# A state-space block ahead of a mixture of experts on eight cores: moved instructions before the experts, and C's rows kept in memory eight times

## The chip, the cores and the metric

The kernel runs on the 8 cores of one Trainium2 chip. Every core computes 128 of the 1,024 rows (4 sequences of 256 positions) on its own, with no traffic to another core. The metric is the device time in microseconds (us) of the slowest core. Three runs of the kernel before had a median of 84.54 us (84.31 to 84.95).

## The reference, cut to what matters

Two residual blocks. The first is a selective state-space scan over a context `ctx` (width 128) whose output is gated by the normalised input; the second is a mixture of eight experts and one shared expert.

```python
def _ssm_forward(hidden_states, z, ...):            # hidden_states = ctx, z = layernorm(x)
    x = einsum('ed,bld->bel', in_proj_w, hidden_states)
    u = silu(causal_conv4(x) + conv_b)              # 256 channels
    x_dbl = einsum('ke,bel->bkl', x_proj_w, u)
    dt_lo, Bm, Cm = x_dbl[:, :8], x_dbl[:, 8:24], x_dbl[:, 24:]
    delta = softplus(dt_proj_w @ dt_lo + dt_proj_b)
    A = -exp(A_log)                                 # 256 x 16
    state = state * exp(delta * A) + delta * u * B  # for each position, 16 states a channel
    y = sum_n(state * C) + D * u
    return y * silu(z)
x = x + ssm(...)
xn = layernorm(x)
out = swiglu(xn, shared) + sum_e w_e * swiglu(xn, expert e)   # top 2 of 8, softmax weights
return x + out
```

## The kernel before, in words

The program is written engine by engine, and each engine executes its list in order; semaphores join them. Nothing is scheduled by a planner: the order of the lines is the order of the work. TensorE is PE in the profile, VectorE DVE, ScalarE ACT, GpSimd POOL, and SyncE (SP) issues all DMAs.

**Start.** PE runs eight fillers (`keep_warm(8)`, helper line L320) while the first parameters (`par`) come in, then the input projection (L327). ACT and DVE make the convolution (L592, L790) and `u2` (L795). PE then computes the step sizes and B (`add_step`, L354), turns `u2` to position-major form (`turn_u`, L347) and computes C's rows (L370). DVE makes `du_t` for each channel half (`step_u`, L815) and then copies C's rows to SBUF (`c_rows`, L884).

**C to all partitions.** C is 16 rows of 128 positions on 16 partitions, and every one of the 128 partitions needs all of it. SP writes `c_rows` to a small DRAM tensor `c_wire` (L295), waits for it, and reads it back in four DMAs, one for each group of four states (L299), into `c_all`; every partition reads the same 2 KB. Semaphores `c_in[0..3]` tell when each group is there. Ahead of these DMAs SP has issued three weight matrices (two of the shared expert, `w_whole`, and `w_raw0`), and right behind them it issues the next seven (L310).

**The scan.** There are eight units, `UNITS = (channel half k, group g of four states)`. For unit u: ACT makes four decays, `exp(delta*A)` (L616, two or three buffers ahead: it waits for scan u-3); PE makes the drives into PSUM (`drives`, L398, 8 matmul records a unit, waits for scan u-2) by multiplying `du_t` with diagonals of B (`diag_b`, made by POOL in L724 and, for group 1, by DVE in L825); DVE scans 1,024 columns (L835; the first and last unit in two halves, L858); POOL multiplies the state by C (`parts`, L740, needs `c_in[g]`); PE adds the four states (`add_states`, L420). `RING = 3` states: scan u waits for part u-2.

**Beside the scan.** ACT also rounds weight matrices to their high part (`split_hi`, L574, `w_hi`), and a table `HI_IN_UNIT` says after which unit: one after unit 3 and one after unit 6. Together with `HI_FIRST = 5` this leaves three that ACT makes after the scan, behind a table load (L586). POOL computes the root of the gate's variance (`z_root`, five tiny instructions L711 to L719) between part 1 and part 2; ACT needs it for `z` (L644) after unit 5. ACT copies the last half group of C to PSUM after unit 4 (L639, waits `c_in[3]`).

**To the experts.** PE turns z and its gate (L444), ACT scales the result (`gate_t`, L651), DVE forms the gated output and the mean (L852, L906, L910), PE centres and turns it (L450, L455), ACT copies it (`xc_t`, L658), and PE starts on the shared expert (L486).

**The experts.** Each has three matrices. A matrix is used as a high and a low part (`w_hi`, `w_lo`): ACT makes the high part, POOL the low part (L731) or, for five matrices, DVE (L995, L997). The ring `w_raw` has 8 buffers. The number of high parts that ACT has made by expert i is a table (`highs_by`), so one that is not made before the experts is made in the first pass of the loop.

Of the kernel before, what the change touches and what calls it, by code (L numbers as in the profile page):

```python
# [5 lines left out]
F32 = mybir.dt.float32  # L6
F32R = mybir.dt.float32r
BF16 = mybir.dt.bfloat16
ALU = mybir.AluOpType
# [3 lines left out]
P = 128  # L13
# [3 lines left out]
OWN = 128  # L17
# [4 lines left out]
NS = 16  # L22
# [8 lines left out]
NG = 4  # L31
GROUPS = NS // NG
# [11 lines left out]
AHEAD = 6  # L44
PLAIN_DOWNS = (1, 3)
RING = 3
PARTS = 4
FIRST_MATS = 3
assert IC * H == MAT and WIN == L and BLOCKS == 2
# [34 lines left out]
    return sum(d not in PLAIN_DOWNS for d in range(i + 1))  # L84


HI_IN_UNIT = [0, 0, 0, 1, 0, 0, 1, 0]
HI_FIRST = 5


C_CTX = 0
# [17 lines left out]
def build(nc, xz, xo, params, dt_w, weights, c_wire, out):  # L109
    with ExitStack() as stack:  # L110
# [40 lines left out]
        c_rows = sb("c_rows", [NS, OWN])  # L151
        c_all = sb("c_all", [P, NS, OWN])
# [53 lines left out]
        ps_xdbl = bank[0]  # L206
# [25 lines left out]
        c_sent = sem("c_sent")  # L232
        c_in = [sem(f"c_in{g}") for g in range(GROUPS)]
# [13 lines left out]
        xdbl_done, ut_done = sem("xdbl_done"), sem("ut_done")  # L247
# [35 lines left out]
        @block.sync  # L283
        def _(sp):
            sp.dma_start(par[:, 0:C_FIRST], params[:, 0:C_FIRST]).then_inc(par_in, 16)
            sp.wait_ge(dtw_zeroed, 1)
            sp.dma_start(dtw[0:DR, :], dt_w).then_inc(dtw_in, 16)
            sp.dma_start(par[:, C_FIRST:], params[:, C_FIRST:]).then_inc(par2_in, 16)
            sp.dma_start(xo_sb[:, :], xo).then_inc(xo_in, 16)
            sp.dma_start(xz_sb[:, :, :], xz.rearrange("(k p) h -> p k h", p=P)).then_inc(xz_in, 16)  # L290
            for at, n in enumerate(FETCH):
                i, m = ORDER[n]
                if at == FIRST_MATS:
                    sp.wait_ge(c_rows_done, 1)
                    sp.dma_start(c_wire, c_rows[:, :]).then_inc(c_sent, 16)  # L295
                    sp.wait_ge(c_sent, 16)
                    for g in range(GROUPS):
                        some = slice(g * NG, (g + 1) * NG)
                        sp.dma_start(c_all[:, some, :], c_wire[some, :].unsqueeze(0).to_broadcast([P, NG, OWN])).then_inc(c_in[g], 16)  # L299
                if n in WHOLE:  # L300
                    sp.dma_start(w_whole[m][:, :], weights[EXPERTS[i], m]).then_inc(whole_in[m], 16)
                    continue
                if n in PLAIN:
                    sp.wait_ge(drive_done, len(UNITS))
                    sp.dma_start(w_down[PLAIN[n]], weights[EXPERTS[i], m]).then_inc(down_in[PLAIN[n]], 16)
                    continue
                j = TURN[n]
                if j >= RAW:
                    wait_low(sp, j - RAW)
                sp.dma_start(w_raw[j % RAW][:, :], weights[EXPERTS[i], m]).then_inc(w_in[j % RAW], 16)  # L310
            sp.wait_ge(result_done, 1)
            sp.dma_start(out, result[:, :]).then_inc(out_stored, 16)
            sp.wait_ge(out_stored, 16)

        @block.tensor
        def _(pe):
            def keep_warm(count, bank_of=ps_filler, cols=I):

                for _ in range(count):
                    nc.tensor.matmul(bank_of[:, 0:cols], filler[:, 0:P], filler[:, 0:cols], start=True, stop=True)  # L320

            keep_warm(8)


            pe.wait_ge(par_in, 16)
# [18 lines left out]
            def turn_u(k):  # L344

                for b in range(BLOCKS):
                    mm = nc.tensor.transpose(ps_ut[k][:, b, :], u2[:, k, b * P:(b + 1) * P], ident)  # L347
                mm.then_inc(ut_done, 1)
# [14 lines left out]
            add_step(0, 1).then_inc(dtp_done, 1)  # L363
            add_step(1, 0)
            add_step(1, 1).then_inc(dtp_done, 1)
            turn_u(0)
            turn_u(1)
            pe.wait_ge(par2_in, 16)
            for k in range(KH):
                mm = nc.tensor.matmul(ps_xdbl[0:NS, 0:OWN], xp_w[:, k, 0:NS], u2[:, k, OWN:], start=(k == 0), stop=(k == KH - 1))  # L370
            mm.then_inc(xdbl_done, 1)

            def turn_delta(k):

# [314 lines left out]
        def _(pool):  # L689
# [16 lines left out]
            def z_root():  # L706

                y, v, c, r = rstd[:, 0:KH], neg_half_v[:, 0:KH], nr[:, 0:KH], root[:, 0:KH]
                pool.wait_ge(vneg_done, 1)
                pool.wait_ge(rstd_done, 1)  # L710
                nc.gpsimd.tensor_tensor(c, y, v, ALU.mult).then_inc(zn_link, 1)  # L711
                pool.wait_ge(zn_link, 1)
                nc.gpsimd.tensor_tensor(c, c, y, ALU.mult).then_inc(zn_link, 1)
                pool.wait_ge(zn_link, 2)
                nc.gpsimd.tensor_scalar(c, c, 1.5, None, ALU.add).then_inc(zn_link, 1)
                pool.wait_ge(zn_link, 3)
                nc.gpsimd.tensor_tensor(r, c, y, ALU.mult).then_inc(root_done, 1)
                pool.wait_ge(root_done, 1)
                nc.gpsimd.tensor_tensor(shift[:, :], neg_mean[:, :], r, ALU.mult).then_inc(shift_done, 1)  # L719

            def b_diagonals(first, some):

                for b in range(BLOCKS):
                    ins = nc.gpsimd.tensor_tensor(diag_b[:, b, first:first + some, :],  # L724
                                                  ident.unsqueeze(1).to_broadcast([P, some, P]),
                                                  b_t[:, b, first:first + some].unsqueeze(2).to_broadcast([P, some, P]), ALU.mult)
                return ins
# [6 lines left out]
            def parts(u):  # L734
                k, g = UNITS[u]
                pool.wait_ge(c_in[g], 16)
                pool.wait_ge(scan_done, u + 1)
                if u >= PARTS:
                    pool.wait_ge(y_done, u - PARTS + 1)
                nc.gpsimd.tensor_tensor(part[u % PARTS][:, :, :], state[u % RING][:, :, OWN:],  # L740
                                        c_all[:, g * NG:(g + 1) * NG, :], ALU.mult).then_inc(part_done, 1)
# [17 lines left out]
            b_diagonals(NG // 2, NG // 2).then_inc(diag_b_done, 1)  # L759
            for g in range(2, GROUPS):  # L760
                b_diagonals(g * NG, NG).then_inc(diag_b_done, 1)
            parts(0)
            parts(1)
            z_root()
            parts(2)
            parts(3)
            gate_of_z()
# [8 lines left out]
        def _(dve):  # L776
# [35 lines left out]
            def step_u(k):  # L812
                dve.wait_ge(ut_done, k + 1)
                dve.wait_ge(delta_done, k + 1)
                nc.vector.scalar_tensor_tensor(out=du_t[:, k, :, :], in0=ps_ut[k], scalar=0.5,  # L815
                                               in1=delta_t[:, k, :, :], op0=ALU.mult, op1=ALU.mult).then_inc(du_done, 1)
# [54 lines left out]
            def last_scan():  # L871
# [6 lines left out]
                dve.wait_ge(decay_done, u + 1)  # L878
                half_scan(u, 1).then_inc(scan_done, 1)

            step_u(0)
            step_u(1)
            dve.wait_ge(xdbl_done, 1)
            nc.vector.tensor_scalar(c_rows[:, :], ps_xdbl[0:NS, 0:OWN], 0.5, None, ALU.mult).then_inc(c_rows_done, 1)  # L884
            unit1_diagonals()
            dve.wait_ge(zeros_set, 1)
            early_scan()
# [177 lines left out]
```

## Time and profile before

| | |
|---|---|
| runs | 84.54 us median (84.31 to 84.95) |
| profiled execution, its own time | 84.5 us |
| its span, slowest core (4) | 82.7 us |
| spans of cores 0 to 7 | 81.7, 82.3, 81.4, 82.2, 82.7, 82.0, 81.8, 81.8 us |
| busy on core 4 | PE 76.7, PEld 61.4, DVE 61.6, ACT 60.2, POOL 62.4 us |
| granted clock, mean | 1.00 on every core |

The profile is one execution, shown on its slowest core unless a core is named. The time of an execution is 1.8 us above its slowest span. In a row of a timeline the first number is the start in us from the start of the core's span, the second the length of the (merged) stretch in us, xN the number of instructions, and in brackets the idle time of the engine before it with the instruction that ended it. Starts can be compared between cores only as stretches, since each core's clock begins with its own first instruction.

### The profile page before, as it was taken

The page shows a single profiled execution, that of the slowest core. Times are in us where ns is not written, and L with a number is a line of the kernel's source. Part 1 is how long each engine was busy: PE and PEld are TensorE (multiplying, and loading weights), DVE is VectorE, ACT ScalarE, POOL GpSimd, SP SyncE. Part 2 cuts the span into 40 slices and gives each one's busy share as a digit, 9 for nine tenths or more (in the row PEclk, how much of TensorE's full clock was granted, in tenths as well). Part 3 has the DMA queues.
Part 4 walks back from the last instruction along what each step waited for, and adds up shares of the span by engine and source line. Part 5 has one row for each costly group of instructions (what it writes and reads, how often), then busy time and mean ns, then how long its engine had stood idle before and what let it go on. Part 6 is the DMA issues. An engine that isn't in the chain of part 4 may idle for free.

```text
span 82.7 us, 1300 instructions; the slowest of 8 cores (81.4 to 82.7 us)
## 1 busy us (share of the span) xinstructions
PE 76.7 (93%) x416; PEld 61.4 (74%) x416; DVE 61.6 (74%) x110; ACT 60.2 (73%) x105; POOL 62.4 (75%) x54
## 2 busy tenths in 40 slices
PE   6999799989969999879999999999999999999970
PEld 2386688868766798545578888889888897989960
DVE  0019969999978899936788649998899972999420
ACT  6046889999989987997678997748883798832200
POOL 5006079926289979999999999999999899995000
PEclk9999999999999999999999999999999999999999
DMA  1698860289999998977876784752989994000001
GB/s 9 159 241 209 281 254 6 49 126 105 342 415 374 259 353 301 343 267 188 214 230 220 226 194 188 222 230 85 384 172 297 349 329 166 0 0 0 0 0 63
DMA packets 5366, 16.23 MB, mean 196 GB/s; under 512 B 600, under 2 KB 1256, under 8 KB 5360
## 3 DMA queue, kind: packets, MB, share of 16 engines
q1 hardware_dynamic: 5360, 16.16, 65.5%
q8 instruction: 3, 0.05, 0.3%
q14 instruction: 3, 0.02, 0.1%
HBM read 16.02 MB, written 0.14 MB: 195 GB/s over the span
## 4 chain that ended last, share of the span: by engine, by line
PE 65%; POOL 12%; ACT 9%; issue 7%; DVE 4%; POOLq 0%; ACTq 0%
PE bank L506 14%; PE drives L506 13%; PE drives L549 12%; POOL diag_b L724 7%; PE bank L520 5%; POOL part L740 5%; PE drives L398 4%; PE drives L320 4%; PE drives L528 4%; ACT w_hi L574 4%; DVE conv L790 3%; ACT L586 3%; PE drives L486 2%; PE bank L486 2%; PE bank L420 1%
## 5 line engine op out<-in xcount | busy, mean ns | idle before, releaser
L731 POOL TENSOR_TENSOR w_lo<-w_raw,w_hi 128x1024 fp32r<-128x1024 f32 x18 | 42.5, 2397 | 0.3 <-ACT w_hi L574 0.3
L574 ACT CAST w_hi<-w_raw 128x1024 fp32r<-128x1024 f32 x23 | 23.6, 1049 | 0.0
L398 PE MATMUL drives<-diag_b,du_t 128*128 128x256 f32 x64 | 15.2, 383 | 0.2 <-issue 0.2
L835 DVE TENSOR_TENSOR_SCAN state<-decay,drives 128x1024 f32<-128x1024 f32 x6 | 13.6, 2282 | 1.0 <-POOL part L740 0.8
L398 PEld LDWEIGHTS drives<-diag_b,du_t 128*128 128x128 f32 x64 | 11.5, 190 | 2.4 <-issue 0.9
L616 ACT ACTIVATE decay<-bank,a_neg 128x255 f32<-128x255 f32 x32 | 12.3, 483 | 0.0
L740 POOL TENSOR_TENSOR part<-state,c_all 128x512 f32<-128x512 f32 x7 | 8.8, 1276 | 4.4 <-DMA c_all<-c_wire 3.8
L672 ACT ACTIVATE decay<-drives,half_scale 128x512 f32<-128x512 f32 x9 | 6.2, 690 | 7.2 <-PE drives L506 6.8
L975 DVE SCALAR_TENSOR_TENSOR decay<-decay,drives 128x512 f32<-128x512 f32 x9 | 6.1, 682 | 3.6 <-ACT decay L672 3.6
L724 POOL TENSOR_TENSOR diag_b<-par,b_t 128x256 f32<-128x256 f32 (+1 forms) x8 | 6.3, 826 | 2.9 <-ACT b_t L604 2.9
L995 DVE COPY drives<-w_hi 128x512 f32<-128x512 f32 x10 | 6.9, 692 | 2.0 <-ACT w_hi L574 1.8
L586 ACT ACT_TABLE_LOAD x6 | 7.7, 1283 | 0.8 <-PEq L1057 0.7
L997 DVE TENSOR_TENSOR w_lo<-w_raw,drives 128x512 fp32r<-128x512 f32 x10 | 6.9, 687 | 0.3
L790 DVE SCALAR_TENSOR_TENSOR conv<-drives,par,conv 128x256 f32<-128x256 f32 x6 | 2.6, 480 | 6.0 <-ACT conv L592 5.9
L984 DVE SCALAR_TENSOR_TENSOR state<-decay,wts,bank 128x512 f32<-128x512 f32 x9 | 6.7, 748 | 0.4
L682 ACT CAST hid_hi<-bank 128x512 fp32r<-128x512 f32 x7 | 4.1, 587 | 3.5 <-PE bank L520 3.5
L320 PE MATMUL drives<-const-bfloat16-1.0 128*128 128x512 bf16 (+1 forms) x14 | 5.4, 510 | 1.3 <-PEq L1057 0.8
L506 PE MATMUL drives<-w_hi,xc_hi 128*128 128x512 f32 x16 | 5.9, 447 | 0.0
L420 PE MATMUL bank<-par,part 128*128 128x128 f32 x32 | 5.0, 279 | 0.9 <-POOL part L740 0.8
L1003 DVE TENSOR_TENSOR hid_lo<-bank,hid_hi 128x512 fp32r<-128x512 f32 x7 | 4.8, 685 | 1.3 <-ACT hid_hi L682 1.2
L420 PEld LDWEIGHTS bank<-par,part 128*128 128x128 f32 x32 | 3.6, 140 | 2.6 <-POOL part L740 2.1
L520 PE MATMUL bank<-par,state 128*128 128x128 f32 x36 | 5.4, 272 | 0.0
(130 smaller groups left out, 140.1 us busy)
## 6 DMA issues: line engine op xcount, KB each, us to landing
w_raw<-weights SPq DMA_DIRECT2D x23, 512.0 KB, 8.4
w_whole<-weights SPq DMA_DIRECT2D x2, 512.0 KB, 7.5
c_all<-c_wire SPq DMA_DIRECT2D x4, 256.0 KB, 7.9
diag_b<-weights SPq DMA_DIRECT2D x2, 512.0 KB, 6.6
par<-params SPq DMA_DIRECT2D x1, 262.5 KB, 3.0
xz_sb<-xz SPq DMA_DIRECT2D x1, 256.0 KB, 4.7
xo_sb<-xo SPq DMA_DIRECT2D x1, 128.0 KB, 4.3
out<-result SPq DMA_DIRECT2D x1, 128.0 KB, 1.7
```

The lines of the kernel that those rows point to most:

```text
L398: mm = nc.tensor.matmul(to[:, :, b, :], du_t[:, k, b, :], diag_b[:, b, first:first + some, :], start=(b == 0), stop=True, skip_group_check ...
L420: mm = nc.tensor.matmul(ps_y[k][:, 0:P], part[u % PARTS][:, n, :], ident, start=False, stop=(g == GROUPS - 1 and n == NG - 1), is_transpos ...
L506: mm = nc.tensor.matmul(out_bank, x[:, k, :], w[s][:, k * I:(k + 1) * I], start=(t == 0), stop=(t == len(todo) - 1))
L520: mm = nc.tensor.transpose(ps_hid[i % 2][:, c * P:(c + 1) * P], hid[i % 2][:, c * P:(c + 1) * P], ident)
L549: mm = nc.tensor.matmul(ps_out, h[i % 2][:, c, :], w[s][:, c * H:(c + 1) * H], start=(i == 0 and a == 0 and c == 0), stop=(i == STEPS - 1 ...
L574: nc.scalar.copy(w_hi[j % SPLIT][:, :], w_raw[j % RAW][:, :]).then_inc(w_hi_done, 1)
L586: act.preload_act_table_set(name)
L616: ins = nc.scalar.activation(decay[u % RING][:, n, 1:], ps_delta[k][:, 1:WIN], ACT.Exp, scale=a_neg[:, c:c + 1])
L724: ins = nc.gpsimd.tensor_tensor(diag_b[:, b, first:first + some, :], ident.unsqueeze(1).to_broadcast([P, some, P]), b_t[:, b, first:first ...
L731: return nc.gpsimd.tensor_tensor(w_lo[j % SPLIT][:, :], w_raw[j % RAW][:, :], w_hi[j % SPLIT][:, :].bitcast(F32), ALU.subtract)
L740: nc.gpsimd.tensor_tensor(part[u % PARTS][:, :, :], state[u % RING][:, :, OWN:], c_all[:, g * NG:(g + 1) * NG, :], ALU.mult).then_inc(part ...
L835: nc.vector.tensor_tensor_scan(state[u % RING][:, :, :].rearrange("p n t -> p (n t)"), decay[u % RING][:, :, :].rearrange("p n t -> p (n t ...
```

## The change

Six edits:

1. The constants `HI_IN_UNIT` and `HI_FIRST`: the high parts made beside the scan move from after units 3 and 6 to after units 6 and 7; before the experts four are made in all and not five, and the fifth moves into the expert loop's first pass.
2. Seven fillers at the start and not eight.
3. On PE the matmuls of C's rows stand ahead of the turning of `u2`; on DVE the copy `c_rows` stands ahead of `step_u(0)` and `step_u(1)`.
4. On POOL `z_root` stands ahead of part 0.
5. `c_wire` holds eight copies of C's rows (64 KB and not 8 KB); the write repeats the source rows, and in each read every 16 partitions read a copy of their own.
6. SP waits for all four reads of C before it issues the next seven weight matrices.

```diff
-HI_IN_UNIT = [0, 0, 0, 1, 0, 0, 1, 0]
-HI_FIRST = 5
+HI_IN_UNIT = [0, 0, 0, 0, 0, 0, 1, 1]
+HI_FIRST = 4
...
-                    sp.dma_start(c_wire, c_rows[:, :]).then_inc(c_sent, 16)
+                    sp.dma_start(c_wire.rearrange("r n t -> n r t"), c_rows[:, :].unsqueeze(1).to_broadcast([NS, COPIES, OWN])).then_inc(c_sent, 16)
                     sp.wait_ge(c_sent, 16)
                     for g in range(GROUPS):
                         some = slice(g * NG, (g + 1) * NG)
-                        sp.dma_start(c_all[:, some, :], c_wire[some, :].unsqueeze(0).to_broadcast([P, NG, OWN])).then_inc(c_in[g], 16)
+                        sp.dma_start(c_all[:, some, :], c_wire[:, some, :].unsqueeze(1).to_broadcast([COPIES, P // COPIES, NG, OWN])).then_inc(c_in[g], 16)
+                    for g in range(GROUPS):
+                        sp.wait_ge(c_in[g], 16)
...
-            keep_warm(8)
+            keep_warm(7)
...
             add_step(1, 1).then_inc(dtp_done, 1)
+            pe.wait_ge(par2_in, 16)
+            for k in range(KH):
+                mm = nc.tensor.matmul(ps_xdbl[0:NS, 0:OWN], xp_w[:, k, 0:NS], u2[:, k, OWN:], start=(k == 0), stop=(k == KH - 1))
+            mm.then_inc(xdbl_done, 1)
             turn_u(0)
             turn_u(1)
-            pe.wait_ge(par2_in, 16)
...
+            z_root()
             parts(0)
             parts(1)
-            z_root()
             parts(2)
...
+            dve.wait_ge(xdbl_done, 1)
+            nc.vector.tensor_scalar(c_rows[:, :], ps_xdbl[0:NS, 0:OWN], 0.5, None, ALU.mult).then_inc(c_rows_done, 1)
             step_u(0)
             step_u(1)
-            dve.wait_ge(xdbl_done, 1)
...
-    args.append(nc.dram_tensor("c_wire", (NS, OWN), F32, kind="Internal").ap())
+    args.append(nc.dram_tensor("c_wire", (COPIES, NS, OWN), F32, kind="Internal").ap())
```

How the order moves is shown at three places. The changed file is three lines longer from the top part on, so L574 there is L577, and so on.

ScalarE from the decays of unit 3 to the copy of C after unit 4, before:

```order
L616 ACTIVATE decay<-bank,a_neg 128x255 [waits scan_done,turned_done]
L616 ACTIVATE decay<-bank,a_neg 128x255 x3
L574 CAST w_hi<-w_raw 128x1024 [waits w_in0]
L586 ACT_TABLE_LOAD
L616 ACTIVATE decay<-bank,a_neg 128x255 [waits scan_done,turned_done]
L616 ACTIVATE decay<-bank,a_neg 128x255 x3
L639 COPY bank<-c_all 128x256 [waits c_in3]
```

and of the change:

```order
L619 ACTIVATE decay<-bank,a_neg 128x255 [waits scan_done,turned_done]
L619 ACTIVATE decay<-bank,a_neg 128x255 x3
L589 ACT_TABLE_LOAD
L619 ACTIVATE decay<-bank,a_neg 128x255 [waits scan_done,turned_done]
L619 ACTIVATE decay<-bank,a_neg 128x255 x3
L642 COPY bank<-c_all 128x256 [waits c_in3]
```

The cast `w_hi` that stood between the decays of unit 3 and the table load is gone from there.

ScalarE from the decays of unit 6 to `xc_t`, the operand of the experts, before:

```order
L616 ACTIVATE decay<-bank,a_neg 128x255 [waits scan_done,turned_done]
L616 ACTIVATE decay<-bank,a_neg 128x255 x3
L574 CAST w_hi<-w_raw 128x1024 [waits w_in1]
L616 ACTIVATE decay<-bank,a_neg 128x255 [waits scan_done,turned_done]
L616 ACTIVATE decay<-bank,a_neg 128x255 x3
L649 ACTIVATE result,xo_sum<-xo_sb 128x256 [waits xo_in]
L651 ACTIVATE gate_t<-bank 128x256 [waits gt_done]
L586 ACT_TABLE_LOAD
L574 CAST w_hi<-w_raw 128x1024 [waits w_in2]
L574 CAST w_hi<-w_raw 128x1024 [waits w_in3]
L574 CAST w_hi<-w_raw 128x1024 [waits w_in4]
L658 COPY xc_t<-drives 128x128 [waits xct_done] x2
```

and of the change:

```order
L619 ACTIVATE decay<-bank,a_neg 128x255 [waits scan_done,turned_done]
L619 ACTIVATE decay<-bank,a_neg 128x255 x3
L577 CAST w_hi<-w_raw 128x1024 [waits w_in0]
L619 ACTIVATE decay<-bank,a_neg 128x255 [waits scan_done,turned_done]
L619 ACTIVATE decay<-bank,a_neg 128x255 x3
L577 CAST w_hi<-w_raw 128x1024 [waits w_in1]
L652 ACTIVATE result,xo_sum<-xo_sb 128x256 [waits xo_in]
L654 ACTIVATE gate_t<-bank 128x256 [waits gt_done]
L589 ACT_TABLE_LOAD
L577 CAST w_hi<-w_raw 128x1024 [waits w_in2]
L577 CAST w_hi<-w_raw 128x1024 [waits w_in3]
L661 COPY xc_t<-drives 128x128 [waits xct_done] x2
```

There are now two casts beside the scan here, after unit 6 and after unit 7, and two, not three, between the table load and `xc_t`; the fifth matrix (`w_in4`) is in the expert loop.

TensorE between the step sizes (`step_map`) and the first turned `delta_t`, before:

```order
L354 MATMUL bank<-step_map,u 128x144
L354 MATMUL bank<-step_map,u 128x128 x4
L347 MATMUL drives<-par,u 128x128 x2
L347 MATMUL bank<-par,u 128x128 x2
L370 MATMUL drives<-u,par 16x128 [waits par2_in]
L370 MATMUL drives<-u,par 16x128
L378 MATMUL bank<-par,delta_t 128x128 [waits b_t_done,delta_done]
```

and of the change:

```order
L357 MATMUL bank<-step_map,u 128x144
L357 MATMUL bank<-step_map,u 128x128 x4
L371 MATMUL drives<-u,par 16x128 [waits par2_in]
L371 MATMUL drives<-u,par 16x128
L350 MATMUL drives<-par,u 128x128 x2
L350 MATMUL bank<-par,u 128x128 x2
L381 MATMUL bank<-par,delta_t 128x128 [waits b_t_done,delta_done]
```

The two matmuls of C's rows (16x128) now come ahead of the four that turn `u2`; everything behind starts after the same work as before.

## Rows read from the trace of the kernel before

**Rows 1.** The cores: span and mean granted TensorE clock of each.

```profile
core 3: 82.2 us, clock 1.000
core 4: 82.7 us, clock 1.000
```

**Rows 2.** The chain that ended last, core 4: start us, us, what.

```profile
36.41 1.10 PE drives L486 x2
...
80.16 0.42 DVE result L1009
```

**Rows 3.** Timeline of core 4: start us, us, engine, line, operation.

```profile
18.95 1.28 POOL L740 TENSOR_TENSOR part<-state,c_all 128x512 f32<-128x512 f32 x1 [1.85 <-DMA c_all<-c_wire]
...
22.18 1.26 POOL L740 TENSOR_TENSOR part<-state,c_all 128x512 f32<-128x512 f32 x1 [1.95 <-DMA c_all<-c_wire]
...
24.68 2.51 POOL L740 TENSOR_TENSOR part<-state,c_all 128x512 f32<-128x512 f32 x2
```

**Rows 4.** Timeline of core 3, VectorE, 12 to 37 us.

```profile
13.90 2.33 DVE L858 TENSOR_TENSOR_SCAN state<-decay,drives 128x512 f32<-128x512 f32 x2
16.15 6.71 DVE L835 TENSOR_TENSOR_SCAN state<-decay,drives 128x1024 f32<-128x1024 f32 x3
23.24 6.73 DVE L835 TENSOR_TENSOR_SCAN state<-decay,drives 128x1024 f32<-128x1024 f32 x3 [0.38 <-ACT decay L616]
29.89 2.31 DVE L858 TENSOR_TENSOR_SCAN state<-decay,drives 128x512 f32<-128x512 f32 x2
```

**Rows 5.** Timeline of core 3, ScalarE, 12 to 37 us.

```profile
19.13 1.09 ACT L574 CAST w_hi<-w_raw 128x1024 fp32r<-128x1024 f32 x1
...
21.54 1.57 ACT L616 ACTIVATE decay<-bank,a_neg 128x255 f32<-128x255 f32 x4
22.98 0.40 ACT L639 COPY bank<-c_all 128x256 f32<-128x256 f32 x1
...
30.90 0.39 ACT L651 ACTIVATE gate_t<-bank 128x256 f32<-128x256 f32 x1 [0.57 <-PE bank L444]
...
32.60 2.94 ACT L574 CAST w_hi<-w_raw 128x1024 fp32r<-128x1024 f32 x3
```

**Rows 6.** Timeline of core 3, TensorE, 27 to 37 us.

```profile
27.80 1.97 PE L398 MATMUL drives<-diag_b,du_t 128*128 128x256 f32 x8 [0.21 <-issue]
...
34.08 0.38 PE L455 MATMUL drives<-par,mean_down 128*128 128x128 f32 x2
...
35.84 1.10 PE L486 MATMUL drives<-w_whole,xc_t 128*128 128x512 f32 x2 [0.83 <-ACT xc_t L658]
```

**Rows 7.** Timeline of core 4, ScalarE, the tanh of expert 1.

```profile
41.96 0.69 ACT L672 ACTIVATE decay<-drives,half_scale 128x512 f32<-128x512 f32 x1 [1.35 <-PE drives L506]
```

**Rows 8.** Timeline of core 4, 11 to 14 us, the first units.

```profile
11.58 0.61 PE L370 MATMUL drives<-u,par 128*16 128x128 f32 x4
...
12.22 0.28 DVE L884 TENSOR_SCALAR c_rows<-drives 16x128 f32<-16x128 f32 x1
...
12.43 1.33 DVE L825 SCALAR_TENSOR_TENSOR diag_b<-bank,par 128x512 f32<-128x512 f32 x2
```

**Rows 9.** DMA issues of core 4: count, KB each, us to landing.

```profile
c_all<-c_wire SPq DMA_DIRECT2D x4, 256.0 KB, 7.9
...
c_wire<-c_rows SPq DMA_DIRECT2D x1, 8.0 KB, 1.4
```

**Rows 10.** DMA issues of core 2 between 12 and 24 us.

```profile
c_all<-c_wire SPq DMA_DIRECT2D x4, 256.0 KB, 3.8
```

**Rows 11.** Windows of core 4: stretch, us, granted clock, DMA share, GB/s.

```profile
21.50:23.50 2.00, 1.00 1.01 402
```

**Rows 12.** Timeline of core 3, 0 to 9.2 us, start of the kernel.

```profile
0.76 3.57 PE L320 MATMUL drives<-const-bfloat16-1.0 128*128 128x512 bf16 x8 [0.76 <-PEq L1057]
...
3.73 1.60 PEld L327 LDWEIGHTS drives<-par 128*128 128x128 f32 x4 [0.30 <-DMA par<-params]
4.12 1.80 PE L327 MATMUL drives<-par 128*128 128x259 f32 x4
```

More of the change, by code:

```diff
@@ L46 @@
 RING = 3
+COPIES = 8
 PARTS = 4
@@ L365, in _ @@
             add_step(1, 1).then_inc(dtp_done, 1)
-            turn_u(0)
-            turn_u(1)
             pe.wait_ge(par2_in, 16)
@@ L371, in _ @@
             mm.then_inc(xdbl_done, 1)
+            turn_u(0)
+            turn_u(1)
             def turn_delta(k):
@@ L879, in last_scan @@
                 half_scan(u, 1).then_inc(scan_done, 1)
+            dve.wait_ge(xdbl_done, 1)
+            nc.vector.tensor_scalar(c_rows[:, :], ps_xdbl[0:NS, 0:OWN], 0.5, None, ALU.mult).then_inc(c_rows_done, 1)
             step_u(0)
             step_u(1)
-            dve.wait_ge(xdbl_done, 1)
-            nc.vector.tensor_scalar(c_rows[:, :], ps_xdbl[0:NS, 0:OWN], 0.5, None, ALU.mult).then_inc(c_rows_done, 1)
             unit1_diagonals()
```

## The prediction

> **What bounds the kernel now.** I read the cores first [rows 1]: the slowest, core 4, takes 82.7 us, and core 3, at the same granted clock, 82.2. The execution took 84.5 us, 1.8 more than the slowest span; the runs shown have a median of 84.54, so sums made against the profiled execution carry over to the median.
>
> Next the chain of waits [rows 2]. From 36.41 us on it is TensorE alone, up to the last add on VectorE at 80.16: 43.75 us of matmuls for the experts. No wait on a weight, a cast or a DMA stands in it. The change touches nothing that these matmuls do, so the question is when TensorE can start at its line L486: 36.41 on core 4, 35.84 on core 3 [rows 6].
>
> Then the stretch ahead, engine by engine. On core 4 GpSimd twice sits idle for C: 1.85 us before part 0 and 1.95 before part 1 [rows 3]. Since scan u needs part u-2, these waits reach VectorE. Core 3 shows the same stretch with that wait nearly hidden: its scans start at 13.90, its last unit at 29.89, 15.99 later, and the only gap is 0.38 us before unit 4, where VectorE waits for the decays [rows 4]. Those decays are late because ScalarE did a cast of 1.09 us at 19.13 and a table load in front of them [rows 5]: they end at 21.54 + 1.57 = 23.11, and the scan starts at 23.24. So two things hold the scans: C on some cores (core 4: 0.5 us of span over core 3), one cast on all.
>
> After the scan ScalarE is the limit: `gate_t` at 30.90 (it waited for TensorE), a table load, three casts from 32.60 to 35.54 [rows 5], then the copy `xc_t`, and TensorE starts at 35.84, 0.30 after the casts' end [rows 6]. The matmuls that make its input end their first half at 34.08 + 0.38 = 34.46, over 1 us before the casts end. That is the largest stall that the change attacks.
>
> **The change part by part**, on core 3's clock.
>
> *Casts.* The cast after unit 3 goes. The decays of unit 4 end 1.09 earlier, at 22.02, and unit 4 can start when unit 3 ends: 16.15 + 6.71 = 22.86, a gain of 0.38 [rows 4, 5]. What is late next is TensorE: a unit's drives take 1.97 [rows 6] plus the adding of a part, about the 2.24 of a scan (6.71 / 3), so it keeps up but lends nothing. The cast that comes after unit 7 puts 1.09 between the last decays and `gate_t`; ScalarE is 1.09 ahead through the cast that went, so it still waits for TensorE there, and the new cast costs nothing. Behind the table load two casts stand and not three: 2.94 x 2/3 = 1.96, a gain of 0.98. The one left over goes into the expert loop's first pass: ScalarE was idle for 1.35 us before the tanh of expert 1 [rows 7], and a cast is 1.09 at most, so it is covered, with 0.26 to spare. Without that cover the tanh would slip by what is lacking, up to 1.09. POOL takes this matrix as its fifth and has four others to work on before it.
>
> *C's rows ahead of the turning of u2.* On TensorE 0.61 us [rows 8] moves ahead of four short turns: C is ready about 0.55 earlier, and `c_rows`, which stood behind both `step_u`, starts about 0.57 us ahead of 12.22, so SP writes C that much earlier. The price: both `du_t` come later by about 0.55 on TensorE's side. VectorE had `c_rows` (0.28, its successor 0.21 later) behind them, which now lies in front in idle time, so the diagonals of unit 1 start near 12.76, 0.34 after 12.43. They end at 13.76 on core 4 [rows 8], the first scan started 0.15 later because its decays were later, so 0.2 of the 0.34 shows. TensorE's drives of unit 0 lose some 0.1, beside that. Cost 0.2 (0 to 0.4).
>
> *z_root ahead of part 0.* From the end of part 1 (22.18 + 1.26 = 23.44) to 24.68 it takes 1.24 us [rows 3]. POOL's diagonals ended at 18.95 - 1.85 = 17.10, so part 0 may start at 18.34, before it did on core 4, and ends at 19.6; the scan of unit 3 needs it at 16.15 + 2 x 2.24 = 20.6. Part 1 ends 1.28 later, at 20.9, and is needed at 22.9. So it is free, and the gate's scale comes earlier, which only shortens ScalarE's path.
>
> *Eight copies, and the wait on SP.* The write grows from 16 to 128 pieces of 512 bytes: 1.4 us to landing before [rows 9]; between 0 and 0.5 more, I take 0.2. So the reads are issued 0.1 to 0.5 us earlier than before. They took 7.9 us to landing on core 4 [rows 9] and 3.8 on core 2 [rows 10], the same DMAs at the same place, so the price depends on who else reads. Now no weight lies behind them. Bounds for the whole 1.05 MB: at the 402 GB/s that core 4's DMAs reach with weights [rows 11] 2.6 us; at the other end core 4's 7.9, doubled if fewer engines carry it, 15.8. I take 5 to 6 us behind a first 1.5 to 2, so all of C is in at about 21. Deadlines: part 0 by 19.5, unit 4's copy on ScalarE, which needs the last group, at 22.98 - 1.09 = 21.9; but in the old trace a copy at 22.98 [rows 5] goes with a last unit at 29.89 and one cast between, so up to about 22.8 nothing is lost, and beyond it each us costs one.
>
> The read's outermost dimension is now the 8 copies, where it was 128 partitions. The Trainium skill (DMA: Bandwidth & Descriptors, Rules for kernel authors) says that an outermost dimension of c below 16, such as a leading broadcast of c copies, confines a DMA to at most c of the 16 engines. By that rule the full-rate 2.6 us become 5.2 (an estimate from that page's rule and the window's rate), and the slower case below is the rule at its dearest; the rows here show no such DMA.
>
> The weights behind C: seven matrices of 0.52 MB. At 402 GB/s one takes 1.3. If SP issues them at 21, the first is there near 24.5 and the seventh near 32; the cast after unit 7 wants the first of them, about 2 us before `gate_t` at 30.7, so near 28.7; the next two are wanted from 32.4 on, the rest in the experts. Hidden, with 4 us to spare. Nothing else is queued behind SP's wait until the drives are done.
>
> *Seven fillers.* Eight take from 0.76 to 4.12, 0.42 each, which for 512 columns is the 1.2 GHz level. `par` landed at 3.73 [rows 12], so the first real matmul can start near 3.9. Gain 0.2, less what the lower clock takes back of it: 0.15 (0 to 0.25).
>
> *Sum.* The last scan: -0.38 + 0.2 = -0.18, so `gate_t` and what follows shift by that: casts from 32.42, two of them, to 34.38; TensorE's input at 34.28 + a copy; start at 34.38 + 0.30 and a little for two waits of equal age = 34.75. That is 1.09 before core 3's 35.84, and 1.66 before core 4's 36.41, as its wait for C is gone. Slowest core: 82.2 - 1.09 - 0.15 = 80.95, with the 1.8 outside the span 82.8 us. Against 84.5 that is 1.7 us or 2.0% less.
>
> **The rivals.**
>
> *Half of it: C stays a bound.* The waits for C shrink but the last group comes only at 23.5 to 24.5 (on core 4 even the second was waited for until 22.18 [rows 3]). Then 0.7 to 1.7 us over 22.8 are paid and only the casts' 0.98 and the filler are kept: 83.5 to 84.5, middle 84.0. For it: 7.9 us on core 4 against 3.8 on core 2 show how far these reads can stretch. Against: much of that stretch lay in the shared queue with weights, which now wait.
>
> *Slower: the reads run on half of the engines, and copies don't speed them.* The mechanism is one: 8 copies outermost, 8 engines, each packet as slow as on core 4. Place: ScalarE's copy after unit 4. Price: 15.8 us from an issue near 15 put the last group at 30.8, 8 us past 22.8: 90.8; at one and a half times the old length, 11.9, it is 26.9 and 82.8 + 4.1 = 86.9, which I take for this case. It decides against the change from 25.4 us on. For it: the leading 8 of the source. Against: core 2 shows 3.8 us for the same bytes, and on core 4 weights of the same queue lay among the packets, which they no longer do; doubled, 3.8 is 7.6, which still ends before 22.8.
>
> *The clock.* With seven fillers a gap opens ahead of the first matmul, and TensorE stays longer at its lower level. If it did through unit 0, C's 0.61 and one unit's 1.97 double: +2.6, 85.4. Against: the gap is 0.2 us.
>
> *The copies do nothing.* If all that helps is that the weights wait, the time is the same 82.8: it needs only C by 22.8.
>
> **How the numbers follow.** A measurement of this kernel tells about 1% from no change: below 83.7 is faster, above 85.4 slower. Forecast case, including the copies that do nothing: 0.72, all faster, its own range 82.3 to 83.5. C stays a bound: 0.18, of which a third lies below 83.7. Slower through the engines: 0.06. Clock: 0.04, half of it above 85.4. So faster 0.78, same 0.14, slower 0.08. The range for 8 in 10 takes the forecast's lower end and half of the C case: 82.2 to 84.1.
>
> **What would show it.** In the changed profile: POOL's parts 0 and 1 no longer end a wait for `c_all`; last half group in before 22.8; scans of units 1 to 7 without a gap, the last unit starting 15.6 us after the first; two casts between the table load and `xc_t`, TensorE's L486 (now L489) near 34.7; 43.7 us from there to the end. I am wrong if ScalarE's copy of C waits beyond 23, if the w_raw of the cast after unit 7 is waited for, or if the chain leaves TensorE inside the experts.

## The result and the profile after

The kernel before had a median of 84.75 us (84.31 to 84.98) beside the change's 87.13 us (86.49 to 87.29): a ratio of 1.026, 95% interval [1.0202, 1.0319]. The change is slower. A ratio, here and below, leaves out executions that ran slow as a whole (one half of the chip at a lower clock, or over 1.5% above the fastest of the same kernel), and can so differ a little from the quotient of the medians. The profiled execution took 87.29 us, 1.8 more than its slowest span, as before.

Three cores of the changed kernel, with span and mean granted TensorE clock; the clock of the five others is 1.000.

```profile
core 2: 81.7 us, clock 1.000
core 3: 85.5 us, clock 0.979
...
core 5: 84.6 us, clock 0.999
```

Before, all eight lay between 81.4 and 82.7 us. Now they fall into two groups, and the trace's records of DMA completions show what divides them: the end of C's last group on each core, beside its span.

| core | 0 | 1 | 2 | 3 | 4 | 5 | 6 | 7 |
|---|---|---|---|---|---|---|---|---|
| last group of C in, us | 23.45 | 25.82 | 23.23 | 25.95 | 23.15 | 26.11 | 25.61 | 25.61 |
| span, us | 82.0 | 84.4 | 81.7 | 85.5 | 81.7 | 84.6 | 84.2 | 84.3 |

From core 2 to core 5, C is 2.88 us later and the span 2.9 longer: one to one. Only core 3 lies off that line, by about 1 us.

ScalarE of core 3 after (start us, us, engine, line, operation, in brackets the idle time before it):

```profile
19.26 1.28 ACT L589 ACT_TABLE_LOAD   x1
20.55 1.57 ACT L619 ACTIVATE decay<-bank,a_neg 128x255 f32<-128x255 f32 x4
25.98 0.38 ACT L642 COPY bank<-c_all 128x256 f32<-128x256 f32 x1 [3.85 <-DMA c_all<-c_wire]
26.29 1.56 ACT L619 ACTIVATE decay<-bank,a_neg 128x255 f32<-128x255 f32 x4
...
35.15 0.39 ACT L654 ACTIVATE gate_t<-bank 128x256 f32<-128x256 f32 x1 [0.89 <-PE bank L447]
...
36.85 1.99 ACT L577 CAST w_hi<-w_raw 128x1024 fp32r<-128x1024 f32 x2
```

The decays of unit 4 end at 22.12, 0.99 earlier than before [rows 5], because the cast is gone. Then ScalarE stands for 3.85 us in front of the copy of C. That is ScalarE's longest wait; the cast of before would have covered about 1 us of it, and the decays of unit 5 are queued behind it. VectorE of core 3 after, the scans:

```profile
14.02 2.32 DVE L861 TENSOR_TENSOR_SCAN state<-decay,drives 128x512 f32<-128x512 f32 x2
16.33 8.91 DVE L838 TENSOR_TENSOR_SCAN state<-decay,drives 128x1024 f32<-128x1024 f32 x4
27.98 2.29 DVE L838 TENSOR_TENSOR_SCAN state<-decay,drives 128x1024 f32<-128x1024 f32 x1 [2.74 <-ACT decay L619]
30.65 2.29 DVE L838 TENSOR_TENSOR_SCAN state<-decay,drives 128x1024 f32<-128x1024 f32 x1 [0.38 <-ACT decay L619]
33.97 2.33 DVE L861 TENSOR_TENSOR_SCAN state<-decay,drives 128x512 f32<-128x512 f32 x2 [1.03 <-PE drives L401]
```

Units 1 to 4 follow without a gap: the 0.38 of [rows 4] is gone, as forecast. Unit 5 then waits 2.74 for its decays. The last gap is a third matter, and TensorE of core 3 shows it:

```profile
26.43 1.89 PE L401 MATMUL drives<-diag_b,du_t 128*128 128x256 f32 x8
30.37 3.50 PE L401 MATMUL drives<-diag_b,du_t 128*128 128x256 f32 x8 [2.05 <-issue]
```

The last unit's drives took 3.50 us where [rows 6] have 1.97. The windows of core 3 after (stretch, then busy us and counts of PE, PEld, DVE, ACT and POOL, granted clock, DMA share, GB/s) have the reason, and the read of C as well:

```profile
17.00:19.00 2.00, 1.75 (x8) 1.25 (x7) 2.00 (x2) 2.00 (x7) 1.21 (x7) 1.00 0.50 94
19.00:21.00 2.00, 2.00 (x13) 1.76 (x12) 2.00 (x2) 1.97 (x4) 1.05 (x1) 1.00 0.33 123
...
28.00:30.00 2.00, 0.32 (x2) 0.00 (x0) 2.00 (x1) 1.97 (x6) 0.79 (x2) 1.00 0.73 225
...
31.00:32.00 1.00, 1.00 (x4) 0.73 (x4) 1.00 (x1) 1.00 (x3) 1.00 (x2) 0.50 1.09 242
```

After the idle stretch the granted clock is 0.50, the 1.2 GHz level of the two, while TensorE does the drives. While only C is read, the DMA engines are busy for half of their time or less, at 94 to 123 GB/s here; of the four stretches of 2 us from 15 to 23 us none passes 0.53 on any core. The trace's marks of completion fit eight engines of sixteen: each of the four reads left 16 marks in the kernel before, all late in it, and leaves 9 in the change, one about 1 us after the issue and eight when its data is in. SyncE's queue of core 3 after gives the times around the read:

```profile
12.03 0.34 SPq L296 DMA_DIRECT2D c_wire<-c_rows  x1
14.10 2.78 SPq L300 DMA_DIRECT2D c_all<-c_wire  x4
26.03 4.41 SPq L313 DMA_DIRECT2D w_raw<-weights  x6
```

From the first read's issue to the end of C pass 25.95 - 14.10 = 11.85 us for 1.05 MB, 88 GB/s. POOL meets the same wait earlier, three times where this core before had it once, for 1.37 us ahead of part 1:

```profile
18.78 1.28 POOL L743 TENSOR_TENSOR part<-state,c_all 128x512 f32<-128x512 f32 x1 [0.47 <-DMA c_all<-c_wire]
21.58 1.27 POOL L743 TENSOR_TENSOR part<-state,c_all 128x512 f32<-128x512 f32 x1 [1.53 <-DMA c_all<-c_wire]
24.62 2.68 POOL L743 TENSOR_TENSOR part<-state,c_all 128x512 f32<-128x512 f32 x2 [1.76 <-DMA c_all<-c_wire]
```

The chain of core 3 after is TensorE alone from L489 on, 43.76 us, as in [rows 2]:

```profile
39.15 1.10 PE drives L489 x2
...
82.91 0.42 DVE result L1012
```

### The profile page after: what moved, and what is told of

The parts are those of the page before. It is cut to its first block, busy times and chain, and to the rows that moved or that the text cites. A ratio compares the mean times of both kernels' runs of the same rounds, so it can differ in the third digit from the quotient of the medians.

```text
span 85.5 us, 1300 instructions; the slowest of 8 cores (81.7 to 85.5 us)
## 1 busy us (share of the span) xinstructions
PE 78.6 (92%) x415; PEld 62.9 (74%) x415; DVE 61.6 (72%) x110; ACT 60.4 (71%) x105; POOL 62.5 (73%) x54
## 4 chain that ended last, share of the span: by engine, by line
PE 53%; DVE 1%; issue 1%; DVEq 0%
PE bank L509 13%; PE drives L509 13%; PE drives L552 12%; PE bank L523 5%; PE drives L531 4%; PE drives L489 2%; PE bank L489 2%; PE drives L458 1%; PE drives L453 1%; DVE result L1012 0%; DVE bank L855 0%; PE bank L479 0%; DVE xo_sb L904 0%; PE drives L323 0%; DVE part L848 0%
## 5 line engine op out<-in xcount | busy, mean ns | idle before, releaser
L577 ACT CAST w_hi<-w_raw 128x1024 fp32r<-128x1024 f32 x23 | 23.8, 1051 | 0.3 <-DMA w_raw<-weights 0.3
L401 PE MATMUL drives<-diag_b,du_t 128*128 128x256 f32 x64 | 16.8, 412 | 2.4 <-issue 2.3
L401 PEld LDWEIGHTS drives<-diag_b,du_t 128*128 128x128 f32 x64 | 12.5, 204 | 5.0 <-issue 3.0
L619 ACT ACTIVATE decay<-bank,a_neg 128x255 f32<-128x255 f32 x32 | 12.3, 485 | 0.0
L323 PE MATMUL drives<-const-bfloat16-1.0 128*128 128x512 bf16 (+1 forms) x13 | 4.9, 500 | 0.8 <-PEq L1060 0.8
```

What stands on the lines that cost most here:

```text
L401: mm = nc.tensor.matmul(to[:, :, b, :], du_t[:, k, b, :], diag_b[:, b, first:first + some, :], start=(b == 0), stop=True, skip_group_check ...
L577: nc.scalar.copy(w_hi[j % SPLIT][:, :], w_raw[j % RAW][:, :]).then_inc(w_hi_done, 1)
L619: ins = nc.scalar.activation(decay[u % RING][:, n, 1:], ps_delta[k][:, 1:WIN], ACT.Exp, scale=a_neg[:, c:c + 1])
```

## The experiments

The theory after this: the leading 8 of the read confines it to half of the engines (A); I call such a read confined, and one over all 16 engines spread. Rivals: the copies or their larger write are at fault (B), SP's wait starves the weights (C), the moved and dropped instructions (edits 1 to 4, "the moves") are (D), or TensorE's clock is (E). "C in" is the range over the cores of the end of the last group, in the profiled execution. Kernels of one group share a chip and the runs of the kernel before; a ratio is to that kernel's time on the same chip. The recorded expectations name the theories by letters of their own: in them B is a slow memory, and C the moves.

### First group: copies and the shape of the read (before: 86.69 us)

On this chip every core of every kernel, the one before included, had a mean clock of 0.95 to 0.98, and the kernel before is 2 us longer with it. The change itself was not run here; in its first profile C is in at 23.2 to 26.1.

**One copy, old read.** All of the change but edit 5:

```diff
-sp.dma_start(c_wire.rearrange("r n t -> n r t"), c_rows[:, :].unsqueeze(1).to_broadcast([NS, COPIES, OWN]))
+sp.dma_start(c_wire, c_rows[:, :])
...
-sp.dma_start(c_all[:, some, :], c_wire[:, some, :].unsqueeze(1).to_broadcast([COPIES, P // COPIES, NG, OWN]))
+sp.dma_start(c_all[:, some, :], c_wire[some, :].unsqueeze(0).to_broadcast([P, NG, OWN]))
```

> The change with one copy of C in memory, read by all 128 partitions as in the kernel before; the moves and the wait on SyncE stay. Theory A (the leading dimension of 8 copies puts the read on half of the 16 DMA engines): the DMA share in the read goes above 0.55, the last group of C lands by 20 us on most cores, ScalarE's copy of C waits for nothing, and the time is 82.8 us, 0.98 of before. Theory B (the memory gives C slowly, however many engines ask, and copies do not matter): C lands at 23 to 26 as in the change, time 86 to 87, 1.02. Theory C (the moves themselves cost): C lands early and the time is still above 85.

Measured 0.9776 [0.9744, 0.9807], C in at 19.1 to 21.0, and ScalarE's copy waits for C on no core.

**Sixteen copies.** `COPIES = 16`, each read by 8 partitions; the leading dimension is 16.

> The change with 16 copies, 8 partitions on each: the leading dimension of the read is 16. Theory A: all engines carry it again, the last group lands by 20 us, 0.98 of before. Theory B: as in the change, 1.02 to 1.03. If copies have a worth of their own beside the engines, C lands earlier here than with one copy by over 0.5 us.

Measured 0.9909 [0.9878, 0.994], C in at 20.8 to 23.1: later than the 20 us expected, and less gained. The write of 128 KB took 2.9 us to landing on core 3, where 8 KB take 1.4.

**One copy, read in the new shape.** The write as before; the read:

```diff
+c_wire[some, :].unsqueeze(0).unsqueeze(0).to_broadcast([COPIES, P // COPIES, NG, OWN])
```

> One copy in memory, but the read is written with 8 outermost and 16 inside, so only the shape of the access differs from the run with one copy. Theory A: DMA share at most 0.5 in the read, C lands at 23 us or later and the time is that of the change, 1.02 to 1.03, or above it if all reading one place costs in addition. Theory B: the same as the run with one copy, whatever that is.

Measured 1.0107 [1.0059, 1.0154], a little less than the 1.02 to 1.03 expected, C in at 22.4 to 26.8, with 9 marks of completion for each read. The window of core 2 while C is read (columns as above):

```profile
17.00:19.00 2.00, 1.74 (x9) 1.24 (x8) 2.00 (x2) 2.00 (x6) 0.89 (x5) 1.00 0.49 116
```

The profile is of an execution of 89.07 us; in the two that the ratio goes by, 87.53 and 87.54 us, the cores lie as far apart (81.7 to 85.7 us), while those of the first kernel stay within 0.8 us.

**Eight copies by turn.** Partition p reads copy p mod 8, so that the leading dimension is 16:

```diff
-c_wire[:, some, :].unsqueeze(1).to_broadcast([COPIES, P // COPIES, NG, OWN])
+c_wire[:, some, :].unsqueeze(0).to_broadcast([P // COPIES, COPIES, NG, OWN])
```

> Eight copies as in the change, but partition p reads copy p mod 8, so that 16 is outermost and the copies are inside. Theory A: all engines, C by 20 us, 0.98. Theory B: 1.02 to 1.03. Against the 16 copies it shows whether it matters that an engine stays on one copy.

Measured 0.9818 [0.9782, 0.9854], C in at 20.4 to 22.9, later than the 20 us expected, with 16 marks for each read.

What follows: the third kernel has no copies and is 3.4% above the first, from which it differs only in the shape of the read. The fourth has the change's eight copies and its write, and is as fast as the first within the intervals; from the change it differs only in the order in which the read takes partitions and copies, with 16 outermost and not 8. A stands, B falls as the cause of the slowdown, and D falls too, as the first kernel has all the moves. The copies are worth nothing either: one copy has C in earliest of the three reads that are not confined, and the reads start 0.6 us later when 64 KB are written in place of 8.

### Second group: SP's wait, and the copies alone (before: 85.13 us)

**The change once more.**

> The change unaltered, on the chip of the other runs of this call, as their yardstick. 1.02 to 1.03 of before, as measured at first; the last group of C at 23 to 26 us, DMA share at most 0.5 while C is read.

Measured 1.015 [1.0066, 1.0234], C in at 22.8 to 25.9. The ratio is below the 1.02 to 1.03 expected; the interval reaches into it.

**One copy, no wait on SP.** Edit 5 undone as above, and edit 6 too.

> The moves alone: one copy, read as before, and no wait on SyncE before the weights. If the wait on SyncE is what freed C from the weights, C lands up to 23 us again on some cores and the time is 0.985 to 0.99; if it gave nothing, 0.977, as with one copy and the wait.

Measured 0.987 [0.9792, 0.9948], C in at 19.3 to 24.1.

**The change without the wait.**

```diff
-for g in range(GROUPS):
-    sp.wait_ge(c_in[g], 16)
```

> The change without the wait on SyncE, so the weights follow the eight-engine reads at once. Theory A: the eight engines that carry C also carry weights, but those stand behind C in their rings; the other eight run ahead with weights. C lands at 23 to 27 and the time is 1.02 to 1.035. If the wait itself were what makes the change slow (weights late), the time falls below 1.00 here.

Measured 1.076 [1.0683, 1.0837], C in at 24.5 to 31.4, well past the 1.02 to 1.035 and the 23 to 27 us expected. So the expectation's picture, in which the weights stand behind C and leave it alone, does not hold. On core 2, where the last two groups land at 28.60 and 30.86, the windows (columns as above) show the weights in among C: first a share of half, then all engines at 274 GB/s with C still out.

```profile
19.00:21.00 2.00, 1.07 (x5) 0.58 (x4) 1.18 (x1) 1.99 (x4) 1.20 (x1) 1.00 0.46 91
...
27.00:29.00 2.00, 0.54 (x3) 0.14 (x1) 0.42 (x1) 0.00 (x0) 0.33 (x1) 1.00 1.04 274
```

**Eight copies and their read in the kernel before.** Edit 5 alone.

> The kernel before with only the eight copies and their read, no moves, no wait. Theory A: C lands 3 to 5 us later than before, all of it past the 22.8 us from which it counts, so 1.03 to 1.05 of before. Theory C (the moves cost, the copies do not): 1.00.

Measured 1.100 [1.0899, 1.1101], C in at 25.3 to 31.8: more than expected. Five cores had C only after 28 us; the slowest, core 1, then waits 8.2 us for it at ScalarE's copy, and its mean granted clock is 0.963. Part of the 10% is this clock: after 5.18 us of idle time the last unit's drives there take 3.75 us in place of 1.97, at a granted clock of 0.50.

```profile
35.70 3.75 PE L399 MATMUL drives<-diag_b,du_t 128*128 128x256 f32 x8 [5.18 <-issue]
```

What follows: rival C falls. The wait is worth 6% beside the confined read, since weights issued behind C otherwise delay it. That they do so by taking turns with C on its eight engines is likely, but which engine carries what the trace does not tell. The eight copies with their read, and no wait, make the old kernel 10% slower.

### Third group: the casts, and the wait beside the old read (before: 84.80 us)

**The casts alone.** Edit 1 in the kernel before.

> The kernel before with the two tables of the change alone (casts after units 6 and 7, four ahead of the experts); C is written once, read as before, SP does not wait, the other moves are undone. My step of the prediction: one cast of 0.98 us less behind the table load on every core, and 0.38 more on cores whose fourth unit waited for the decays; the last cast is covered in the experts. So 1.0 to 1.3 us less, a ratio of 0.985 to 0.989. Rival: the cast that is left over pushes back the first pass of the experts (the tanh of expert 1 later by up to 1.09 us), and the time stays within 0.5% of the kernel before.

Measured 0.9957 [0.9926, 0.9988]: the rival's number, but not its cause, as the experts take no longer. From TensorE's first matmul of the shared expert to the end are 82.3 - 35.96 = 46.3 us on core 6, and were 82.2 - 35.84 = 46.3 on core 3 before. Cores where C came early gained all of it (80.1 and 80.2 us on cores 1 and 4, where the best core before had 81.4), the others little. The profile is of an execution of 85.21 us, but one of 84.27 us has the same spread, 80.2 to 82.5. ScalarE of its core 6, C in at 23.73, and then of its core 4, C in at 19.78:

```profile
23.75 0.38 ACT L639 COPY bank<-c_all 128x256 f32<-128x256 f32 x1 [1.58 <-DMA c_all<-c_wire]
...
31.88 0.43 ACT L651 ACTIVATE gate_t<-bank 128x256 f32<-128x256 f32 x1
```

```profile
29.92 0.38 ACT L651 ACTIVATE gate_t<-bank 128x256 f32<-128x256 f32 x1 [0.16 <-PE bank L444]
```

On core 6 `gate_t` no longer waits for TensorE: ScalarE lost its lead in front of C, so the cast after unit 7 is in the way after all. Its `gate_t` is at 31.88, where core 4 before had 31.47.

**One copy, with the wait.** The first kernel of the first group.

> The change with one copy and the old read (128 partitions outermost), beside the next kernel on one chip, so that SP's wait is priced alone. All of C at 19 to 21 us, no wait for C that reaches VectorE, ratio 0.975 to 0.982 as on the other chip (0.9776). If the wait on SP is worth nothing with the old read, this and the next are equal.

Measured 0.9804 [0.9756, 0.9851], 83.02 us, C in at 19.6 to 21.5.

**One copy, without the wait.**

> As the kernel before this one, without SP's wait for the four reads of C (weights are issued right behind them). C shares the queue and the engines with weights and is all in at 22 to 24 us. On a chip of its own it gave 0.987. If the wait is worth what the prediction's rival for C says (a last group at 24 instead of 20 costs about 1 us on the slowest core), 0.985 to 0.99, so 0.8 to 1.0% above the kernel with the wait. If the wait is worth nothing, 0.975 to 0.982.

Measured 0.9826 [0.9797, 0.9856], 83.39 us, C in at 21.2 to 22.9. With the old read, the two cannot be told apart. The wait brings C some 1.5 us forward, but without it even the latest core is only 0.3 past the time from which it counts (22.6, below). All moves together, with one copy and no wait, give 1.7% (1.3% in the second group), the casts alone 0.4%. So the casts bring most of their worth only beside the others: they free ScalarE, and the earlier C lets the slowest cores have it. What the other moves give without the casts was not run.

Of the kernel with one copy and the wait, the slowest core is core 6, 81.1 us. Its scans (VectorE) and ScalarE:

```profile
14.12 2.32 DVE L861 TENSOR_TENSOR_SCAN state<-decay,drives 128x512 f32<-128x512 f32 x2
16.43 13.36 DVE L838 TENSOR_TENSOR_SCAN state<-decay,drives 128x1024 f32<-128x1024 f32 x6
29.77 2.33 DVE L861 TENSOR_TENSOR_SCAN state<-decay,drives 128x512 f32<-128x512 f32 x2
```

```profile
22.07 0.40 ACT L642 COPY bank<-c_all 128x256 f32<-128x256 f32 x1
...
30.81 0.38 ACT L654 ACTIVATE gate_t<-bank 128x256 f32<-128x256 f32 x1 [0.46 <-PE bank L447]
...
32.50 1.99 ACT L577 CAST w_hi<-w_raw 128x1024 fp32r<-128x1024 f32 x2
```

And TensorE's start on the experts there, with a window of core 2 of the same kernel while C is read:

```profile
34.81 1.10 PE L489 MATMUL drives<-w_whole,xc_t 128*128 128x512 f32 x2
```

```profile
17.00:19.00 2.00, 1.75 (x9) 1.24 (x8) 2.00 (x2) 1.98 (x7) 1.75 (x5) 1.00 1.03 203
```

Seven units without a gap, the last 15.65 us after the first, no wait for C at the copy, TensorE at 34.81. In this window the DMA engines are busy all the time, at 203 GB/s, where core 3 of the change has 0.50 and 94 GB/s; in one of those stretches of 2 us every core of this kernel reaches a share of 0.80 to 1.13, and no core of the change passes 0.53. This is what the prediction described for the change.

### Fourth group: the clock (before: 84.75 us)

**The change, TensorE kept busy.**

```diff
+if u + 2 == len(UNITS) - 1:
+    pe.wait_ge(decay_done, GROUPS)
+    keep_warm(12, bank_of=bank[6][:, I // 2:], cols=I // 2)
 drives(u + 2)
```

> The change with one addition: TensorE executes 12 fillers (bf16, 256 columns, no reader) ahead of the last unit's drives, which is where it sat idle for 1.5 to 2.05 us on the five cores whose last group of C came at 25.6 to 26.1 us, and where on core 3 of the change's profile its clock then fell to the lower level (drives 3.50 us against 1.97). If the clock is a part of the loss, as I think, the fall goes: no stretch below full clock between 28 and 36 us on any core, drives of the last unit 1.97 everywhere, and the slowest core gains up to 1.5 us where it fell: about 1.005 to 1.02 of the kernel before, where the change measured 1.026 and, on another chip, 1.015. Rival: the clock falls only now and then and on a core that would not be the slowest anyway, or the fillers' own time (1.3 us of the gap) delays the drives as much: 1.015 to 1.03 as the change itself. Both expect all of C at 23 to 26 us, as without the fillers.

Measured 1.0246 [1.0206, 1.0287], C in at 22.9 to 26.5. Core 0, the slowest, on TensorE and then on ScalarE:

```profile
28.84 1.50 PE L323 MATMUL bank<-const-bfloat16-1.0 128*128 128x256 bf16 x12
30.89 1.97 PE L401 MATMUL drives<-diag_b,du_t 128*128 128x256 f32 x8 [0.54 <-issue]
```

```profile
26.50 0.38 ACT L645 COPY bank<-c_all 128x256 f32<-128x256 f32 x1 [4.51 <-DMA c_all<-c_wire]
...
34.63 0.44 ACT L657 ACTIVATE gate_t<-bank 128x256 f32<-128x256 f32 x1
```

No core has a stretch at the lower level there, all last drives take 1.9 to 2.0, the fillers delay nothing (0.46 to 0.58 us of idle time is left behind them on the late cores), and the kernel is still 2.5% slower than before. E falls as the cause. The clock is not without a price: in three of the change's four first executions one core has a mean clock of 0.98, in two of them the slowest core, and in the profiled one it cost core 3 about 1 us. But with the clock kept the median is 86.74 us against the change's 87.13, beside 84.75 before in both, and the two intervals overlap.

## Why the prediction was wrong, point by point

- **The step that failed:** "I take 5 to 6 us behind a first 1.5 to 2, so all of C is in at about 21". Measured 23.2 to 26.1: 9.5 to 12.3 us from the first issue. The term holds for the old read (one copy with the wait: 19.6 to 21.5); what it missed is what the leading 8 adds to such a read. Two slips made it. The 3.8 us of [rows 10], which I doubled to 7.6 to dismiss the rival, is the median of one DMA from issue to landing; on that core the four together ran from 13.2 to 19.45, 6.3 us, and on core 4 for 9.5 and not the 7.9 of [rows 9]. And the full rate was taken from weights [rows 11], while C comes at 130 to 161 GB/s over the whole read even in the one-copy kernel of the third group (cores 2 and 5: 8.1 and 6.5 us). The rule that I cited from the Trainium skill (DMA: Bandwidth & Descriptors, Rules for kernel authors), an outermost dimension below 16 confines the DMA, is borne out: a DMA share of 0.50 against 1.03, and 1.015 to 1.026 against 0.978 to 0.982. The error was to apply its factor to 2.6 us, and not to the length of such a read. On the mean of the cores the read took 11.1 us in the change and 7.5 in the one-copy kernel, so half of the engines cost half as much again, not double.
- **The rival that came true** is "Slower: the reads run on half of the engines, and copies don't speed them": 26.9 us and 86.9 forecast, 26.1 and 87.1 measured. I gave it 0.06. Its mechanism is what came; that the number is so near is partly luck: it started the reads near 15, where they were issued at 13.4 to 14.1, and took one and a half times 7.9, the median of single DMAs, where the old reads of that core took 9.5 together.
- **The deadline** was right in kind, one to one, and 0.2 off in size. Fourth group, core 0: copy to `gate_t` are 34.63 - 26.50 = 8.13 us of ScalarE without a gap. With the forecast `gate_t` at 30.72 the copy must start by 22.6, not 22.8.
- **The sum closes** on core 3: 25.98 - 22.6 = 3.4 for C, and 35.15 - (25.98 + 8.13) = 1.04 for the lower clock, make 4.4, the distance from 34.75 to 39.15; the span adds the 0.15 that I had taken off it for the filler. The clock was a rival at another place, the start; the fall after an idle stretch inside the scan was not foreseen.
- **The casts:** the gap before unit 4 went, two stand behind the table load (1.99), the fifth is covered in the experts (43.76 us there, as before). Right on cores with early C. "The new cast costs nothing" holds only while ScalarE has its lead, so the part alone gave 0.4% and not the 1.1 to 1.5% then expected.
- **C's rows first:** C's rows were ready at 11.72 on core 3, 0.50 before; the first scan started at 14.02 and not 13.90, 0.12 later (0.2 forecast).
- **The larger write:** 2.1 us to issue of the reads against 1.4, so 0.7 and not 0.2, outside my bounds of 0 to 0.5. It ate the half microsecond just named: the reads are issued at 14.10, before at 13.92. It would not have mattered by itself: eight copies by turn gave 0.982.
- **z_root, seven fillers, weights:** z_root stands ahead of part 0 (from 16.99 to 18.3) and delays nothing that shows: in the one-copy kernel the scans run without a gap. The first matmul comes at 3.89 and not 4.12, but the step sizes' matmuls at 9.01 and not 9.07: 0.06, not 0.15. The weights behind the wait held ScalarE up for 0.3 us once, in the change, where they came 5 us later than forecast.
- **Everything but the read:** with one copy, the same moves and the wait give 82.89 us in the profiled execution and 83.02 in the median, against the 82.8 that I had put down for the change.

## What to carry to other kernels

Look at the outermost dimension of a DMA's source and destination first: here a leading 8 in place of 128 cost some 3.7 us of transfer (mean of the cores) and 3 to 5% of the kernel, more than the 2% that all the other moves gave. A transfer's time is read from first issue to last landing of the same kind of transfer, not from a median of single DMAs or from the rate of another pattern. And removing a cover (here a cast in front of a wait) is worth only what the wait behind it leaves, so pair such a move with the one that brings the waited-for data forward.

## What the runs showed of the hardware that was not expected

- 128 partitions that read one and the same 2 KB are no slower than with eight copies: in the new shape C is in at 22.4 to 26.8 with one copy and at 22.8 to 26.5 with eight, in the spread shape at 19.1 to 21.5 and 20.4 to 22.9.
- A confined DMA is hurt far more by others in the queue than a spread one: with weights behind it C ended at 24.5 to 31.8 (22.4 to 26.8 without), and only at 19.3 to 24.1 in the old shape (19.1 to 21.5 without).
- The lower clock after an idle stretch is not regular: core 3 fell after 2.05 us of idle time before the last drives (3.50 us), cores 1 and 5 after 1.93 and 1.92 did not (1.97). Why core 3 alone fell is open.
- Why C ends near 23 us on some cores and near 26 on others, and on different cores in each execution, was not settled.
